# A graph network's last stage: three parts of a looked-up row, summed on TensorE instead of on VectorE

**Trace summary.** The page is one execution under the profiler, slowest core; times in us unless marked ns, Lnnn a source line. Parts: engine busy times, 40 slices in busy tenths (PEclk is TensorE's granted clock), DMA queues, the critical chain, the costliest instruction groups (busy, mean ns, idle before and its releaser), DMA issues.

```text
span 10559.5 us, 155261 instructions
## 1 busy us (share of the span) xinstructions
PE 8424.6 (80%) x51313; PEld 4401.3 (42%) x51313; DVE 4386.9 (42%) x10069; ACT 2421.5 (23%) x5988; POOL 4907.8 (46%) x3525
## 2 busy tenths in 40 slices
PE   5988888879889997999999999998888555555553
PEld 5444444435545553333333333332333344444443
DVE  3999999985544433000000000000000355555555
ACT  0566778870000000101111110100000011111111
POOL 1999999700000002455445545550000377777774
PEclk6999999989899998999999999999999655555555
DMA  1124334559789998999999999999999533333334
GB/s 26 39 109 174 157 156 181 216 180 320 269 305 366 365 353 296 389 387 391 386 389 391 389 387 390 389 389 410 410 410 410 174 63 62 62 63 63 63 62 41
DMA packets 1499990, 2660.61 MB, mean 252 GB/s; under 512 B 567637, under 2 KB 949749, under 8 KB 1478583
## 3 DMA queue, kind: packets, MB, share of 16 engines
q1 hardware_dynamic: 1380535, 2467.16, 63.8%
q0 software_dynamic: 111680, 114.40, 5.5%
q10 hardware_dynamic: 7536, 76.01, 1.8%
HBM read 2330.11 MB, written 359.04 MB: 255 GB/s over the span
## 4 chain that ended last, share of the span: by engine, by line
SPq 36%; POOL 30%; PE 18%; issue 8%; DVE 6%; DMA 1%; POOLq 0%; ACT 0%; DVEq 0%; ACTq 0%
SPq L629 28%; POOL slots L764 23%; PE ps L1157 15%; SPq L618 8%; POOL work L764 7%; DVE B L1387 2%; PE ps L1031 1%; DVE F L1385 1%; PE ps L1167 1%; DMA slots<-W_d 1%; PE ps L1107 0%; DMA slots<-coef_d 0%; DVE ST L1636 0%; DMA slots<-hv_d,JS 0%; SPq L535 0%
## 5 line engine op out<-in xcount | busy, mean ns | idle before, releaser
L1157 PE MATMUL ps<-slots,F 128*49 128x448 f32 x13720 | 3196.5, 561 | 322.3 <-DMA slots<-W_d 322.0
L818 POOL DMA_INDIRECT coef_d<-work,IS x1568 | 1519.1, 969 | 3527.3 <-DVE work L1627 3075.5
L764 POOL DMA_INDIRECT slots<-hv_d,JS x1664 | 1625.9, 977 | 1710.0 <-DVE JS L1749 1203.9
L1157 PEld LDWEIGHTS ps<-slots,F 128*49 128x49 f32 x13720 | 1008.1, 127 | 2240.1 <-issue 2211.2
L1068 PE MATMUL ps<-F,B 128*128 128x392 bf16 x7374 | 1670.1, 333 | 20.3 <-ACT B L905 17.6
L1387 DVE SCALAR_TENSOR_TENSOR B<-side,slots 128x384 bf16<-128x384 bf16 x2458 | 1484.1, 604 | 0.0
L1157 PE MATMUL ps<-slots 128*49 128x448 bf16 x14406 | 1390.1, 354 | 62.6 <-DVEq L1741 41.5
L1243 PE MATMUL ps<-slots 128*128 128x49 f32 x3328 | 758.0, 415 | 778.1 <-DVE slots L1773 778.1
L1636 DVE COPY ST<-ps 49x448 f32<-49x448 f32 x238 | 149.3, 627 | 2425.9 <-PE ps L1157 2418.7
L764 POOL DMA_INDIRECT slots<-rec_d,slots x160 | 971.9, 6074 | 284.6 <-DVE slots L1329 225.1
L905 ACT ACTIVATE B<-B,slots 128x128 bf16<-128x128 bf16 x2458 | 967.3, 404 | 493.6 <-DVE B L1387 491.2
(11 more groups left out here) (272 smaller groups left out, 6224.3 us busy)
## 6 DMA issues: line engine op xcount, KB each, us to landing
slots<-W_d SPq DMA_DIRECT2D x980, 1568.0 KB, 18.9
slots<-Cb_d SPq DMA_DIRECT2D x686, 784.0 KB, 6.7
W_d<-slots SPq DMA_DIRECT2D x56, 2744.0 KB, 8.6
Cb_d<-slots SPq DMA_DIRECT2D x56, 1372.0 KB, 12.0
coef_d<-TMP ACTq DMA_DIRECT2D x8, 5355.0 KB, 17.0
slots<-coef_d SPq DMA_DIRECT2D x208, 204.0 KB, 2.6
work<-ea_d SPq DMA_DIRECT2D x196, 160.0 KB, 14.9
ea_d<-in_edge_attr ACTq DMA_DIRECT2D x25, 1250.0 KB, 7.4
```

The lines of the kernel that those rows point to most:

```text
L764: return g.indirect_dma_start(out=to, out_offset=None, in_=table, in_offset=bass.IndirectOffsetOnAxis(ap=index, axis=0))
L818: g.indirect_dma_start(out=coef_d[:, :], out_offset=bass.IndirectOffsetOnAxis(ap=IS[q][:, c:c + 1], axis=0), in_=CO[:, q, c, :], in_offset ...
L1157: ins = nc.tensor.matmul(part[h][o:o + D1, 0:HALF].rearrange("p (u n) -> p u n", u=UPH), FP[parity][:, m % 3, t, 0:D1] if bf16 else Fb[par ...
```

**Old kernel.**

| | us |
|---|---|
| median of 3 runs | 10560.87 |
| lowest and highest | 10550.29, 10562.37 |
| the profiled execution | 10561.26 |
| its span | 10559.5 |
| busy in the span: TensorE matmul | 8424.6 (80%) |
| TensorE weight load (beside the matmuls) | 4401.3 (42%) |
| VectorE | 4386.9 (42%) |
| ScalarE | 2421.5 (23%) |
| GpSimd | 4907.8 (46%) |

**Reference program.**

```python
def _L3_gnn_ref(h, edge_index, edge_attr, distances, atom_z, node_mult, batch, W1, b1, W2, b2, emb, adaptW, gamma, beta):
    src, dst = (edge_index[0], edge_index[1])
    gate = jax.nn.silu(edge_attr @ W1.T + b1) @ W2.T + b2
    ei = emb[atom_z[src]]
    ej = emb[atom_z[dst]]
    adapt_logit = jnp.sum(ei * (ej @ adaptW.T), axis=-1, keepdims=True)
    gate = gate + adapt_logit
    ...
    msg = gate * h[dst] * (cw * mj)[:, None]
    agg = jax.ops.segment_sum(msg, src, num_segments=N)
    ...
```

**Patch.** The look-up runs three matmuls of 32 columns into one PSUM region, which TensorE accumulates, in place of one of 96 columns. All three use the same weights (LANE_T of that column block). VectorE then multiplies 8 x 32 elements with one instruction in place of 8 x 96 with two, and the reduction reads 256 elements per partition in place of 768. Nothing else changes.

```diff
-        prod = carve(GRP * G3, of=slots).rearrange("p (c n g) -> p c n g", c=GRP, n=3)
+        prod = carve(GRP * G, of=slots).rearrange("p (c g) -> p c g", c=GRP)
...
                     for c in range(GRP):
-                        o = (looked, pair[1])[u][:, c // 4 * 512 + c % 4 * G3:c // 4 * 512 + c % 4 * G3 + G3]
-                        ins = nc.tensor.matmul(o, LANE_T[u][:, c * P:(c + 1) * P], ST3[r][:, c // 2, :], start=True, stop=True)
+                        for m in range(3):
+                            ins = nc.tensor.matmul((looked, pair[1])[u][:, c * G:(c + 1) * G], LANE_T[u][:, c * P:(c + 1) * P],
+                                                   ST3[r][:, c // 2, m * G:(m + 1) * G], start=m == 0, stop=m == 2)
                     ins.then_inc(s_look, 1)
...
-                o = (looked, pair[1])[u]
-                for k in range(2):
-                    c = slice(k * GRP // 2, (k + 1) * GRP // 2)
-                    ins = v.tensor_tensor(prod[:, c, :, :], o[:, k * 512:k * 512 + GRP // 2 * G3].rearrange("p (c n g) -> p c n g", c=GRP // 2, n=3),
-                                          HV[r][:, c, D:D + G].unsqueeze(2).to_broadcast([P, GRP // 2, 3, G]), ALU.mult)
-                st.done(ins)
-                st.done(v.tensor_reduce(adapt[u][:, :], prod.rearrange("p c n g -> p c (n g)"), AX, ALU.add))
+                st.done(v.tensor_tensor(prod, (looked, pair[1])[u][:, 0:GRP * G].rearrange("p (c g) -> p c g", g=G), HV[r][:, :, D:D + G], ALU.mult))
+                st.done(v.tensor_reduce(adapt[u][:, :], prod, AX, ALU.add))
```

**Estimate beforehand.** The prediction took one chain through look-up and message to bound the last stage, with GpSimd's gathers limiting the gain: about 10.05 us per unit, 0.2 x 208 = 40 us less, so 10522 us, range 10475 to 10585.

**Outcome.** New time over old: 1.0047, so close to no change.

The changed kernel takes 10609.4 us (median of 5 runs, 10599.6 to 10617.2) against 10560.5 us before (median of 5): 1.0047 times as long, 95% interval 1.0032 to 1.0062. It was forecast 38 us faster and is 49 us slower. The profiled execution took 10600.5 us, at a mean granted TensorE clock of 0.847 of full speed.

What follows compares the result with a forecast made beforehand.

Steps and rivals of the forecast that it cites:

- What bounds the stage before: Last stage, 208 units at about 10.3 us: one chain through TensorE, ScalarE and VectorE sets the pace, message and look-up counting in full.
- the chain: Scatter matmuls, lane transposes, ScalarE's cast, look-up matmuls, VectorE's message, scatter matmuls again; forecast 0.05 to 0.5 us shorter per unit.
- VectorE's saving: VectorE's message: multiplies from 1.02 to about 0.42 us, reduction from 953 ns to about 0.42 us; 1.1 to 1.15 us less per unit.
- The look-up's cost: TensorE's look-up: 24 matmuls of 32 columns for 8 of 96 take 1.5 to 1.9 us, 0.65 to 1.1 more.
- The row behind the 70 ns: Profile row of 25-column matmuls, taken as the nearest narrow row to price the look-up: 125.7/1792 = 70 ns each.
- The floor set by GpSimd: Eight gathers take 10.25 us per unit, 10.0 at the shortest pitch; a shorter reduction stretches fewer, giving about 10.05.
- The strongest way to slower: Narrow look-up matmuls that reload weights cost 107 ns: look-up 2.7 us, chain 0.75 us longer, time about 10715 us.

**Why the prediction was wrong.**

**The main cause.** The time is 49 us longer because the gathers, issued one by one on GpSimd, became longer: 1009 ns in the mean instead of 977, so 10.50 us per unit of eight instead of 10.25, 53 us over 208 units. A free gather takes about 0.945 us. One that starts while VectorE runs an operation with two SBUF operands, past its first 0.05 us or so, ends no sooner than 0.82 us after that operation. In this loop three such operations are long enough to show: the one-hot comparison of the lanes (1.23 us), the addition of the adaptive number (0.56 us) and the last multiply of the message (0.55 us). The shorter message makes VectorE wait for each unit's gathers to land (630.1 us in all, 10.6 before) and so puts its operations at another point between the gathers. The time that gathers took over 0.945 us grew from 18.0 to 73.6 us at the comparison and from 1.0 to 32.1 at the addition, while it fell from 35.6 to 1.9 at the last multiply. With VectorE's saved 1.13 us per unit filled with multiplies that read PSUM, the kernel took 10558.2 us; with one operand of each of the loop's two-operand operations in PSUM, the gathers took 946 ns and the kernel 10502.4 us. VectorE's and TensorE's work was that of the changed kernel or more in both.

**Which operations hold a gather.** The comparison, the addition and the last multiply, each with two SBUF inputs, stretched gathers; the reduction and the multiplies that read PSUM did not (none over 0.96 us). Moving one input of the comparison to PSUM took its stretch from 73.6 us to nothing, and its time stayed 1.22 us. The Trainium skill, "SBUF — State Buffer", section "Who interferes with whom", states that a VectorE instruction with two SBUF inputs contends with a GpSimd instruction that reads SBUF, since its second input comes through a read interface that the two engines share, and that one with at most one SBUF input outside the two-port modes does not. For what holds a gather this case agrees in every kind; the gather reads its indices from SBUF. The same section reports that a probe did not see two-input operations stall transfers, and infers as the reason that making descriptors needs the write side; for indirect gathers the measurement here decides otherwise.

**What bounds the stage before: half right.** The prediction named the chain from the summing matmuls over the look-up to the message, because the message waited for the look-up and not for the gathers. The wait was read correctly, but once begun the gathers kept the same pace as the chain, 10.25 us, to the last unit, with the same 0.30 us between them and never a wait for VectorE. They had only 1.7 to 2 us to spare: a message began 3.3 to 3.6 us after the instruction of its last gather had ended, and after the change, where it waits for nothing else, it mostly begins 1.6 to 1.7 us after it. A second stream so close behind is as good as a bound.

**VectorE's saving: right.** Forecast 1.1 to 1.15 us per unit, measured 1.13.

**The look-up's cost: wrong in size.** Forecast 1.5 to 1.9 us instead of 0.82, by a price per matmul of 54 to 70 ns. It takes 0.82 us as before. The narrow matmuls and their weight loads follow one another every 27 ns, the wide ones every 80 ns, three times as far apart: what counts in these two forms is the 768 columns that pass in both. The row behind the 70 ns was no near neighbour, as its matmuls load weights of 32 columns and not of 128; whether that makes the difference is not shown. The Trainium skill, "TensorE: Matmul & The Clock Gate", section "Weight-path perf modes — Fast Weight Load (FWL) and DoubleRow", gives a theoretical 32 cycles for an fp8 load of 128 columns, an estimated 27 ns at 1.2 GHz, and has two bf16 weights read at a time where it reads four fp8 ones, an estimated 53 ns. The bf16 loads measured here keep the faster pace, one every 27 ns at a granted clock of 0.5. So the chain lost 1.1 us per unit and not 0.05 to 0.5, which made the gathers the only bound. With the 24 narrow matmuls alone, and VectorE's part as before, the kernel took 10559.4 us, the same as before.

**The floor set by GpSimd: the step that failed.** The prediction saw that some gathers stretch until a VectorE operation ends, and concluded that a shorter reduction stretches fewer, for 10.05 us per unit. It did not ask which operations do it. The reduction had stretched none: 201 gathers started inside it, 56 of them with over 0.15 us of it left, and none took over 0.96 us. The three operations that do hold gathers kept their work and only moved. The floor of 10.0 us was right for unhindered gathers (10.02 measured when none was held), but it is not what this kernel gets: it got 10.50. The strongest way to slower that was named, slow narrow matmuls, did not occur.

**What to carry to other kernels.**

When GpSimd issues indirect gathers beside VectorE, sort the long gathers by the VectorE operation that ended a fixed time before their end. It shows which operations hold them (here only those with two SBUF inputs), and one operand in PSUM freed the gathers. Shortening an operation that does not hold a gather gains nothing there, and may move those that do into a worse place: ask of every saved microsecond where the rest of the loop will then fall. A stream that never waits and keeps the pace of the bottleneck has to be priced as the next bound, with its hindered duration and not its shortest.

**What the runs showed of the hardware that was not expected.**

- A gather held by VectorE ends 0.81 to 0.83 us after the VectorE operation, whichever of the three it is; a free one takes 0.94 us.
- Which of the two is held depends on who comes first. After the change 64 gathers started in the first 0.045 us of the addition: none was stretched, and the addition took 613 ns in the mean instead of 558 (577 over all 208). The 86 that started more than 0.05 us into it met an addition of 558 ns, and all but the 3 that met its last 0.12 us were stretched.
- VectorE's copy of 8 columns, with one SBUF input, waits for gathers too: 176 ns in the mean before, 240 after the change, and 322 with one operand of every two-operand operation in PSUM, where a held copy ends together with the gather (within 5 ns). So a PSUM operand does not free VectorE of every wait.
- With the 24 narrow matmuls alone, and with the changed kernel's saved VectorE time filled again, the gathers took 10.254 and 10.238 us per unit, against 10.253 before, though the message began 4.6 to 4.8 us after its last gather's instruction in the first, and 3.3 to 3.6 us in the other two: one gather's step of 1.25 us apart. Undisturbed gathers need 10.02. It looks as if the stretch ties the two streams together, each unit's last multiply holding one gather at the same place. That reading is not shown: no run tells whether the chain or the gathers pull in the kernel before.
- Accumulating in PSUM with three matmuls of 32 columns costs TensorE no more than one of 96 columns: 168.4 us busy in all either way.
